# Gate-weight loads, combine-weight broadcasts and residual sum of a two-block transformer layer moved to other places

### Which function is being tuned?

```python
x  = L0_attn_x                                   # (2, 1024, 128) float32: 2048 tokens of 128
xn = layernorm(x)
x  = x + attn0(xn) + ffn0(xn)                    # 16 heads of 8, softmax; FFN with blockwise FP4 rounding
xn = layernorm(x)
x  = x + attn1(xn) + moe(xn)                     # linear attention, 4 heads of 32, output bias b_out

def moe(x):                                      # 160 experts, 8 of them chosen for each token
    probs = sigmoid(x @ router_w.T + expert_bias)
    w, idx = top_k(probs, 8);  w = 2.5 * w / sum(w)
    combine = zeros(T, 160).at[rows, idx].set(w)
    h1 = silu(einsum('th,eih->eti', x, w_gate))  # every expert for every token
    routed = einsum('eti,ehi->th', h1 * combine.T[:, :, None], w_down)
    return routed + silu(x @ w_gate_shared.T) @ w_down_shared.T
```

### What does the change do?

Three edits, all in the lists of SP and POOL.

1. SP's loop asks for the gate weights of pair j + 1 where it used to stand just ahead of the down weights of pair j, behind the same wait (`wg_pe` j), in place of asking for those of pair j at the head of pair j's group. The last pair's group is written out, without a gate load for the pair that doesn't exist. The gate weights of pair 2 are asked for ahead of the loop.
2. Ahead of the loop the first half of the combine weights is stored and at once broadcast to the buffers of pairs 0 and 1; then the second half is stored, the gate weights of pair 2 are asked for, and the second half is broadcast.
3. POOL's two additions of 128x2048 become sixteen pieces of two additions of 128x128 each. A piece starts when `m_dve` has reached a count: one piece every 20 steps, that is every five pairs, from pair 0 on.

The number of DMAs, of bytes, of matmuls and of the instructions on DVE and ACT stays as it was.

```diff
-            for half in range(2):
+            def store_combine(half):
                 c = slice(HALF * half, HALF * half + HALF)
                 sp.wait_ge(S["ct_act"], NT // 4 * (half + 1))
                 sp.dma_start(cw_dram[0:P, c], CWT[:, 0, c]).then_inc(S[f"cws{half}"], 16)
                 sp.dma_start(cw_dram[P:NE, c], CWT[0:NE2, 1, c]).then_inc(S[f"cws{half}"], 16)
-            for half in range(2):
-                sp.wait_ge(S[f"cws{half}"], 32)
-                for q in range(2):
-                    load_combine(sp, q, q, half)
-            with sp.Fori(0, NP // 2 - 1) as i:
+
+            store_combine(0)
+            sp.wait_ge(S["cws0"], 32)
+            load_combine(sp, 0, 0, 0)
+            load_combine(sp, 1, 1, 0)
+            store_combine(1)
+            sp.wait_ge(S["wg_pe"], 1)
+            load_gate(sp, 2, 0)
+            sp.wait_ge(S["cws1"], 32)
+            load_combine(sp, 0, 0, 1)
+            load_combine(sp, 1, 1, 1)
+
+            def loads_ahead(i, last):
                 for q in range(2):
                     j = i * 2 + (2 + q)
-                    sp.wait_ge(S["wg_pe"], i * 2 + (1 + q))
-                    load_gate(sp, j, q)
                     sp.wait_ge(S["m_dve"], i * STEPS + (NC * q + NC // 2))
                     load_combine(sp, j, q, 0)
                     sp.wait_ge(S["wg_pe"], i * 2 + (2 + q))
+                    if not (last and q == 1):
+                        load_gate(sp, i * 2 + (3 + q), 1 - q)
                     load_down(sp, j, q)
                     sp.wait_ge(S["m_dve"], i * STEPS + (NC * q + NC))
                     load_combine(sp, j, q, 1)
+
+            with sp.Fori(0, NP // 2 - 2) as i:
+                loads_ahead(i, False)
+            loads_ahead(NP // 2 - 2, True)
...
             pool.drain()
             pool.wait_ge(S["ld_l1"], 16 * 9)
-            pool.wait_ge(S["h_dve"], 2 * NG)
-            nc.gpsimd.tensor_tensor(X[:, :, :], X[:, :, :], XN[:, :, :], ALU.add)
-            pool.drain()
-            nc.gpsimd.tensor_tensor(X[:, :, :], X[:, :, :], outb1[:, :].unsqueeze(1).broadcast_to([P, NT, D]),
-                                    ALU.add).then_inc(S["res_pool"], 1)
+            for t in range(NT):
+                pool.wait_ge(S["m_dve"], NC * NP // NT * t + NC)
+                nc.gpsimd.tensor_tensor(X[:, t, :], X[:, t, :], XN[:, t, :], ALU.add)
+                pool.drain()
+                last = nc.gpsimd.tensor_tensor(X[:, t, :], X[:, t, :], outb1[:, :], ALU.add)
+            last.then_inc(S["res_pool"], 1)
```

### What did one profiled run look like?

The page is one execution under the profiler, slowest core; times in us unless marked ns, Lnnn a source line. Parts: engine busy times, 40 slices in busy tenths (PEclk is TensorE's granted clock), DMA queues, the critical chain, the costliest instruction groups (busy, mean ns, idle before and its releaser), DMA issues.

```text
span 884.4 us, 15963 instructions
## 1 busy us (share of the span) xinstructions
PE 813.3 (92%) x4516; PEld 517.4 (58%) x4516; DVE 709.5 (80%) x1523; ACT 699.2 (79%) x1165; POOL 34.8 (4%) x41
## 2 busy tenths in 40 slices
PE   3768999999989798979999999999999999999997
PEld 2522222222212396847777777777777777777775
DVE  6788842456787669838899999999999999899997
ACT  2769999899989754637788788888878778788786
POOL 1610000000000004000000000000000000000000
PEclk9969999999999999889999999999999999999999
DMA  4000000000000000076877777777777777777773
GB/s 121 1 1 1 1 1 2 1 1 1 1 1 1 1 2 13 31 181 163 201 193 193 202 195 189 200 196 191 198 192 197 189 191 203 183 195 198 195 194 98
DMA packets 66777, 99.89 MB, mean 113 GB/s; under 512 B 29270, under 2 KB 45942, under 8 KB 66742
## 3 DMA queue, kind: packets, MB, share of 16 engines
q1 hardware_dynamic: 66742, 99.44, 43.9%
HBM read 97.04 MB, written 2.36 MB: 112 GB/s over the span
## 4 chain that ended last, share of the span: by engine, by line
PE 49%; DVE 17%; DMA 13%; ACT 8%; issue 6%; SPq 5%; DVEq 2%; ACTq 0%
DMA wg_raw<-in_L_ffn_w_gate_dram 12%; PE PS L1468 6%; PE PS L1470 5%; PE PS L1469 5%; PE PS L1162 5%; PE PS L1475 5%; PE PS L1477 5%; PE PS L1476 5%; SPq L224 4%; ACT E L441 4%; DVE HM L1051 2%; PE PS L1148 2%; ACT SI L576 2%; PE PS L1211 2%; PE PS L1447 1%
## 5 line engine op out<-in xcount | busy, mean ns | idle before, releaser
L576 ACT ACTIVATE SI<-PS 128x512 f32<-128x512 f32 x320 | 191.9, 600 | 86.6 <-PE PS L1470 84.6
L1051 DVE TENSOR_TENSOR HM<-SI,CWB 128x512 f32<-128x512 f32 x320 | 221.4, 692 | 40.4 <-ACT SI L576 18.3
L441 ACT ACTIVATE E<-PS 128x1536 f32<-128x1536 f32 x171 | 233.7, 1498 | 9.1 <-PE PS L1148 8.8
L1056 DVE TENSOR_TENSOR HLo<-HM,HH 128x512 fp32r<-128x512 f32 x320 | 218.8, 684 | 0.1
L382 ACT ACTIVATE HH<-HM 128x512 fp32r<-128x512 f32 x320 | 199.2, 623 | 3.8 <-DVE HM L1051 3.8
L1162 PE MATMUL PS<-E,VS 128*32 128x512 f32 x1024 | 136.2, 612 | 3.6 <-DVE OS L756 2.6
L1468 PE MATMUL PS<-XH,wgH 128*128 128x512 f32 x320 | 134.4, 420 | 0.0
L1475 PE MATMUL PS<-HH,wdH 128*128 128x512 f32 x320 | 128.3, 401 | 0.9 <-DVE HLo L1056 0.9
L1469 PE MATMUL PS<-XL,wgH 128*128 128x512 f32 x320 | 126.9, 397 | 0.0
L1470 PE MATMUL PS<-XH,wgL 128*128 128x512 f32 x320 | 126.8, 396 | 0.0
L1477 PE MATMUL PS<-HH,wdL 128*128 128x512 f32 x320 | 126.8, 396 | 0.0
(11 more groups left out here) (221 smaller groups left out, 858.5 us busy)
## 6 DMA issues: line engine op xcount, KB each, us to landing
CWB<-combine_weights SPq DMA_DIRECT2D x320, 256.0 KB, 3.9
wg_raw<-in_L_ffn_w_gate_dram SPq DMA_DIRECT2D x80, 64.0 KB, 3.5
wd_raw<-in_L_ffn_w_down_dram SPq DMA_DIRECT2D x80, 64.0 KB, 3.7
X<-in_L_attn_x_dram SPq DMA_DIRECT2D x4, 256.0 KB, 3.7
combine_weights<-CWT SPq DMA_DIRECT2D x2, 512.0 KB, 2.9
out_dram<-X SPq DMA_DIRECT2D x4, 256.0 KB, 2.8
combine_weights<-CWT SPq DMA_DIRECT2D x2, 128.0 KB, 3.8
qkvw_raw<-in_L_attn_qkv_w_dram SPq DMA_DIRECT2D x1, 192.0 KB, 3.8
```

The lines of the kernel that those rows point to most:

```text
L441: nc.scalar.activation(E[:, g % RING, 0:w, :], PS[:, 3 * (g % 2):3 * (g % 2) + w, :], ACT.Exp, scale=SCALE0).then_inc(S["exp_act"], 1)
L576: nc.scalar.activation(SI[:, slot % 2, :], bank(4 + slot % 2), ACT.Silu).then_inc(S["s_act"], 1)
L1051: TT(HM[:, slot % 4, :], SI[:, slot % 2, :], CWB[:, q, half, CH * c:CH * c + CH], ALU.mult)\
L1056: TT(HLo[:, slot % 4, :], HM[:, slot % 4, :], HH[:, slot % 4, :].bitcast(F32), ALU.subtract)\
```

### What were the times without the change?

| | |
|---|---|
| median of 3 runs | 882.32 us (880.29 to 882.71) |
| profiled execution: time, span of the trace | 886.64 us, 884.4 us |
| PE busy | 813.3 us, 92% of the span |
| DVE busy | 709.5 us, 80% |
| ACT busy | 699.2 us, 79% |
| POOL busy | 34.8 us, 4% |
| granted PE clock, mean | 0.98 of full |
| DMA | 99.89 MB, 113 GB/s over the span |

### What did the forecast say?

PE was taken to bound the kernel, losing time to waits for gate weights. 13.3 + 7.3 + 4.0 - 1.0 = 23.6 us gave 858.7 to 863.0 us, forecast as 860.0, range 854 to 872.

### What happened to the run time?

Run time went down by 3.3%.

The changed kernel takes 855.0 us in the median (853.8 to 856.7); its ratio to the kernel before, run beside it on the same chip, is 0.9665 (95% interval 0.963 to 0.970). That kernel took 884.6 us there, so the gain is 29.6 us (27 to 33). The forecast was 860.0 us, from a sum of 23.6 us: the way and the place were right, the size 6 us too small. The profiled execution took 856.67 us with a span of 854.9 us, where the one before had 886.64 and 884.4.

A forecast was written before the change was run, and what follows sets the result against it.

The forecast's parts named there:

- The place of the loss: Expert loop: PE sets the pace, and its only sizeable wait is for gate weights, 24 times, 14.5 us.
- rival (a): Loop: another arrival takes the gate weights' place, or their load delays the down weights; 872.0 us, chance 0.07.
- The price of edit 1 in the loop: Turn 4 to turn 79: earlier gate weights bring 75 pairs from 6.06 to 5.88 us, gain 13.3 us.
- all upper bounds: Gains at their largest: 13.3 us in the loop, 7.7 at its start, 6.4 in routing; 854.9 us.
- The start of the loop: Turn 2 no longer waits 4.95 us and the clock holds; gain 7.3 us, bounds 4.95 and 7.7.
- Routing: Without POOL's additions holding DVE, `k_max(1)` starts 3.6 us earlier; gain 4.0 us, bounds 3.0 and 6.4.
- POOL in the loop: Sixteen pieces of two additions may hold DVE beyond the 0.67 us cushion; cost 1.0 us, bounds 0 and 14.6.
- the other bound: POOL addition of 128x128 in the loop, priced by a scalar operation of the same shape: at least 0.79 us.
- (b): Loop: additions on POOL take nearer to 0.79 us and each piece makes PE wait; 872.3 us, chance 0.07.
- (c): Loop: the lock between DVE and POOL costs more than all that is won; 888.1 us, chance 0.04.
- (d): Loop: the lock costs about what is won, some 0.77 us per addition; 882 us, no change, chance 0.02.
- The profiled execution against the median: Whole kernel: the profiled execution's 4.3 us above the median lie in the removed DMA waits (863.0 us) or elsewhere (858.7).

The follow-up runs named there:

- e4_half: Changed kernel, but gate weights of even pairs asked for at the old late place, those of odd pairs a pair ahead; ratio 0.988 (0.982 to 0.994).
- e7_four: Changed kernel with eight additions of 128x128 per POOL piece in place of two; turn 4 to turn 79 in 447.70 us, against 434.50.
- e6_whole: Changed kernel with POOL's additions whole again, two of 128x2048 mid-loop; turn 4 to turn 79 in 444.82 us, against 434.50.
- e8_sixteen: Changed kernel with 32 additions per POOL piece in place of two; turn 4 to turn 79 in 505.22 us, against 434.50.
- e1_gate: Kernel before with only the earlier gate-weight requests, POOL adding in routing and no broadcast ahead of the second store; ratio 0.974 (0.970 to 0.979).
- e2_halves: Kernel before with only the first half of the combine weights stored and broadcast ahead of the second half's store; ratio 0.993 (0.991 to 0.996).

### Why was the prediction right or wrong?

**The place of the loss: right.** PE was the bound, the gate weights' wait was what it lost time to, and with an earlier request the wait went whole. The down weights landed at least 1.5 us ahead of their turn from turn 5 on, 2.2 us in the middle, where 2.7 had been expected; PE never waits for them, so rival (a) falls.

**The price of edit 1 in the loop: wrong, and this is the step that failed.** "That is the pace of PE without the wait" was said of 5.88 us, read from 21 pairs whose gate weights had landed before the turn that ends them. But all of these began with a turn that had waited, and the restart of that turn lies in the pair. The pace without any wait, 5.80 us, stood in two pairs of the same trace. The term was 75 x (6.06 - 5.88) = 13.3 us; measured are 75 x (6.058 - 5.793) = 19.85 us. Edit 1 alone and e4_half show it. The upper bound of 13.3 us was no bound either, since it was the same reading; with 5.80 it would have been 19.4. So the 27.4 us of all upper bounds, beyond which the forecast saw a chance of 0.03, lay under the 29.6 us that were measured.

**The start of the loop: right, a little small.** 7.3 us against 8.07. The 0.4 us taken off for DVE's wait for the second half wasn't needed, and the two pairs from turn 2 to turn 4 went at 5.80 in place of 5.88.

**Routing: right.** 4.0 us against 4.28, by the mechanism named: DVE's 6 us were won only as far as PE's keys for `k_max(1)`. It now waits 2.08 us for them and starts `k_max(1)` 3.6 us earlier, counted from the last addition of block 0, as forecast. The clock no longer falls there; that little of this shows in the time was also right, 0.7 us of up to 3.05. But the clock didn't fall in every execution of that stage with POOL's additions in it, so this part of the 4.28 us is luck of the one that was profiled.

**POOL in the loop: right, a little large.** 1.0 us was put in, none is seen: 5.793 us in pairs with and without a piece, and edit 1 alone, without the pieces, has the same loop. The nearer row gave the price: 0.28 us was estimated, about 0.27 us is what one addition holds a DVE instruction for. The recorded durations, 0.72 to 0.94 us, lie near the other bound, but hold POOL's own wait, and even the 0.46 us of an addition that met nothing are more than what one holds. Rivals (b), (c) and (d) fall; e7_four shows from where they would decide, at between two and eight additions in a row. The page "SBUF — State Buffer" of the Trainium skill (section "Who interferes with whom") describes this lock, and e6_whole and e7_four agree with it: 4.58 and 0.94 us for instructions of 0.68. What the rule doesn't decide is whether the bound engine feels it. Of the two rows of routing that the prediction set beside it only L973 (2.55 us) has two inputs in SBUF; L974 (4.48 us) has one, `tsum`, so it was held too but is no instance of the rule as the prediction put it. Nor does every addition meet a `weigh` or a `low`, as the prediction had it: in each piece the first passes beside the splitting.

**The profiled execution against the median: wrong guess.** I let 860.0 stand between 858.7 and 863.0, because the 4.3 us above the median could lie in DMA waits. Block 0, which no edit touches, took between 332.5 and 337.9 us in the nine profiled executions of this study. That spread is wide enough to hold the 4.3 us; that they lay there isn't shown, and where in block 0 it arises stays open. It also hides 2.67 us of the gain in the two traces shown here: 32.2 us from the end of block 0 on, 29.5 us over the spans.

### What carries over to other kernels?

To price a wait that comes in every round of a loop, compare with rounds that neither begin nor end with it; a round that only ends without the wait still holds the restart of the one ahead. A request queue in a fixed order can make a load late whose buffer has long been free, and moving the request one group ahead is then worth the whole wait; moving half of the requests is worth far less than half (here 3.2 of 19.85 us), since the rest wait longer. Work on POOL that reads SBUF beside a DVE that is nearly full is free in small pieces that fit into the cushion ahead of the bound engine, and costs its full length in one piece (here 10.3 us for two of 4.8).

### What did the runs show of the hardware?

- PE, having stood at a turn whose load was late, pays again when it goes on: 0.53 us in place of 0.45 us from the turn to the second matmul behind it (e4_half). 47 of the 75 pairs before began so, about 4 of the 19.85 us.
- DVE and POOL alternate when both have work with two inputs in SBUF queued: DVE instructions of 0.68 us last 0.94 us, with one addition of 128x128 between two of them and never more (e7_four, e8_sixteen). Beside a DVE instruction with one input in PSUM (L1054, 0.28 us) an addition passes without holding it.
- Instructions of DVE on 128x512 start 0.60 us apart when it catches up, against recorded durations of 0.68 and 0.69 us: estimated from these starts, 5.2 us of work in a pair of 5.79, its spare time in the loop is about 10%, not the 5% read from its busy time.
- The DMA engines' share in the loop rose from 0.76 to 0.83, more than the bytes per time (195 to 204 GB/s), without a load being late.
- In the routing stage with POOL's additions PE stood for some 2.8 us in three executions; half the clock followed in one (before, 0.50), the full one in two (e1_gate, e2_halves, 1.00).
